# Twenty-two gated products handed to GpSimd in the last stage of a routed feed-forward kernel

### What is the reference?

```python
B, L, D = (1, 256, 128); E, H, G, K = (64, 32, 64, 16)   # used with two batches of 512 tokens
router_scores = softmax(xt @ Wr + br)
order = argsort(-router_scores, axis=0)                  # per expert, over all tokens
sorted_vals = take_along_axis(router_scores, order, axis=0)
group_score = sorted_vals.reshape(Tq, G, En).sum(axis=1) # groups of 64 in sorted order
_, top_flat = top_k(group_score.reshape(-1), Tq * K)     # the chosen groups
...
fs = where(mask, router_scores, 0.0)
fs = fs / (fs.sum(axis=-1, keepdims=True) + 1e-06)
up   = einsum('td,edh->teh', xt, Wup) + bup
gate = einsum('td,edh->teh', xt, Wgate) + bgate
h = silu(up) * gate * fs[:, :, None]
out = einsum('teh,ehd->td', h, Wdown) + fs @ bdown
```

### What does the change do?

LATE holds 22 units in place of 18, and UNITS 10 in place of 14. Fourteen late units, not ten, are made between the products of UNITS, up to two behind each. The up product of late unit 16 is placed before the spread of the group sums and its gate product behind it; the pairs that follow lie among the flags at other places and in other banks of PSUM. The product of silu and gate of the late units is made by GpSimd, in the order of the tail, once all of them are read out and the chosen scores of both halves are there; VectorE waits for each before it multiplies in the scores. More tiles that are free by then hold silu values.

```diff
--- before.py
+++ after.py
@@ -233,6 +233,7 @@
         fsr = sb("fsr", [P, 2, HALF], F32R)
         hgate = allgs[:, :].rearrange("p (e d) -> p e d", e=E0)
         hgateT = gsb[:, 0:2, :].rearrange("p a t -> p (a t)")
+        spare_slot = sb("spare_slot", [P, HALF])
         rden = sb("rden", [P, 2, TB])
         scale3 = sb("scale3", [P, 2, TB])
         fT = sb("fT", [P, T])
@@ -311,6 +312,7 @@
         late_gate_ps = sem("late_gate_ps")
         late_silu_done = sem("late_silu_done")
         late_gate_done = sem("late_gate_done")
+        late_product = sem("late_product")
         rT_low = sem("rT_low")
         rT_high = sem("rT_high")
         compared = sem("compared")
@@ -345,7 +347,7 @@
                 BY4+2 BT1 AS7+2 BZ0 BL1 BM0+1 AT6 BK4+1 BY5 BO2+1 BP2+1 BX1 BK5+1 AV6 BT2+1 BZ1+2 BL2 BO3+2 CY0+1 BM1+1 AT7
                 BP3+1 AO6+1 CQ0 AV7 AP6+2 BX2 BT3+1 BZ2 BL3 CS0 BY6+3 BM2 CY1 BO4 BK6 BP4+2 BX3+1 AO7+2 CQ1+1 BZ3 AP7+1 CT0
                 BM3 BO5 BP5+1 BT4+1 CV0 BY7 BL4 BK7 BT5+1 CS1+1 CY2+4 BX4+1 BL5+1 BZ4 CQ2 CO0+2 BM4 BX5+1 CP0+1 CT1+1 CY3+1
-                CV1 BO6 BZ5 BP6 CQ3+1 CS2 CS3 BT6+1 DY0+1 BL6+1 CO1 CY4 CT2+1 CP1 BM5 BX6 BO7 BP7 CV2 BZ6 DL0+1 CO2 DY1 BM6
+                CV1 BO6+2 BZ5 BP6 CQ3+1 CS2 CS3 BT6+1 DY0+1 BL6+1 CO1 CY4 CT2+1 CP1 BM5 BX6 BO7 BP7 CV2 BZ6 DL0+1 CO2 DY1 BM6
                 BT7 CP2 CY5 CT3 DL1 CQ4 BL7 CV3+1 DY2 CS4+2 CO3 CY6 BX7 DL2+1 CP3 CQ5 BZ7 CS5 CQ6 BM7 CT4 DY3 CS6 CV4+1
                 CY7+1 CT5 CQ7 CV5+1 CS7 CO4 CT6+1 CO5 DL3+1 CP4 CV6+1 CT7 CP5 CO6+1 CV7 CP6 DY4 CO7+1 DL4 CP7 DY5 DL5 DY6
                 DL6+2 DY7 DL7
@@ -412,9 +414,9 @@
             return (pW, pO)[j - 2][:, P:2 * P]
 
         TAIL = [(c, b) for b in range(2) for c in range(NC)]
-        LATE = [(c, 1) for c in range(NC)] + [(c, 0) for c in range(14, NC)]
+        LATE = [(c, b) for c in range(10, NC) for b in range(2)] + [(c, 1) for c in range(10)]
         UNITS = [(c, b) for c in range(NC) for b in range(2) if (c, b) not in LATE]
-        LATE_INSIDE, LATE_SORT = 10, 12
+        LATE_INSIDE, LATE_SORT = 14, 16
         LATE_ORDER = sorted(range(len(LATE)), key=lambda i: TAIL.index(LATE[i]))
         late_silu = [we[:, k * TB:(k + 1) * TB, :].rearrange("p e d -> p (e d)") for k in range(2)]
         late_silu += [w[:, :, :].rearrange("p i n -> p (i n)") for w in wT]
@@ -422,10 +424,12 @@
         late_silu += [t[:, 0:2, :, :].rearrange("p a b n -> p (a b n)") for t in (yT, o, oT)]
         late_silu += [qT[:, :, :, :].rearrange("p l a n -> p (l a n)")]
         late_silu += [t[:, :, :].rearrange("p a n -> p (a n)") for t in (sB, eB)]
+        late_silu += [rsc[:, :, :, :].rearrange("p j b e -> p (j b e)"), spare_slot[:, :]]
+        late_silu += [w[:, EC * 10:EC * 10 + HALF // EH, :].rearrange("p e h -> p (e h)") for w in (wup, wgate)]
         late_silu += [silu[:, k, :] for k in range(4)]
-        late_silu += [w[:, 0:HALF // EH, :].rearrange("p e h -> p (e h)") for w in (wup, wgate)]
+        late_silu += [fT[:, k * HALF:(k + 1) * HALF] for k in range(2)]
         LATE_BANKS = ((pO, pW), (pTA, pTB)) * (LATE_SORT // 2)
-        LATE_BANKS += ((pS1, pE1), (pTA, pTB), (pS1, pE1), (pTA, pTB), (pS1, pS0), (pTA, pE1))
+        LATE_BANKS += ((pS1, pE1), (pS0, pO), (pS1, pE1), (pTA, pTB), (pS1, pS0), (pTA, pE1))
 
         def bank_of_late_free(pe, i, which):
 
@@ -435,7 +439,7 @@
             if (i, which) == (LATE_SORT, 0):
                 pe.wait_ge(silu_done, len(UNITS))
                 pe.wait_ge(hg_done, len(UNITS))
-            if (i, which) == (LATE_SORT + 1, 0):
+            if (i, which) == (LATE_SORT + 3, 0):
                 pe.wait_ge(allgs_done, 3)
             for k in range(i - 1, -1, -1):
                 if LATE_BANKS[i][which] in LATE_BANKS[k]:
@@ -444,8 +448,7 @@
 
         def late_with(u):
 
-            i = u * LATE_INSIDE // len(UNITS)
-            return i if (u + 1) * LATE_INSIDE // len(UNITS) > i else None
+            return range(u * LATE_INSIDE // len(UNITS), (u + 1) * LATE_INSIDE // len(UNITS))
 
 
 
@@ -645,6 +648,13 @@
             pool.wait_ge(mask_done, 1)
             pool.wait_ge(fs_done, 2)
             nc.gpsimd.tensor_tensor(fs[:, :], gt[:, :], rT[:, :], ALU.mult).then_inc(fs_whole, 1)
+
+            pool.wait_ge(late_silu_done, len(LATE))
+            pool.wait_ge(late_gate_done, len(LATE))
+            pool.wait_ge(fs_done, 4)
+            for i in LATE_ORDER:
+                part = hidden_values(*LATE[i])
+                nc.gpsimd.tensor_tensor(part, late_silu[i], part, ALU.mult).then_inc(late_product, 1)
 
 
         @block.scalar
@@ -865,10 +875,11 @@
                 if u == 1:
                     for bank, of in SCORE_PARTS:
                         nc.scalar.activation(split_scores[:, 0, of], bank[:, of], ACT.Copy).then_inc(rT_high, 1)
-                if late_with(u) is not None:
-                    late_unit(late_with(u))
-            for i in range(LATE_INSIDE, LATE_SORT + 1):
+                for i in late_with(u):
+                    late_unit(i)
+            for i in range(LATE_INSIDE, LATE_SORT):
                 late_unit(i)
+            late_up(LATE_SORT)
             for part, (bank, at, n) in enumerate(((pTA, 0, 256), (pW, 256, 256), (pTB, 512, 512))):
                 act.wait_ge(allgs_ps, part + 1)
                 nc.scalar.activation(allgs[:, at:at + n], bank[:, 0:n], ACT.Copy).then_inc(allgs_done, 1)
@@ -881,6 +892,7 @@
                     nc.scalar.activation(larger_act[i - 1], larger_act[i - 1], ACT.Relu).then_inc(compared_act, 1)
             steps.wait()
             nc.scalar.activation(larger_act[BY_ACT - 1], larger_act[BY_ACT - 1], ACT.Relu).then_inc(compared_act, 1)
+            late_gate(LATE_SORT)
             late_unit(LATE_SORT + 1)
             late_unit(LATE_SORT + 2)
             late_up(LATE_SORT + 3)
@@ -1155,21 +1167,20 @@
             for u, (c, b) in enumerate(UNITS):
                 at_least(pe, silu_done, u - 1)
                 hidden_product(pS[u % 2][:, :], c, 0, b).then_inc(up_ps, 1)
-                if u == 0:
-                    continue
-                at_least(pe, hg_done, u - 1)
-                hidden_product(pE[u % 2][:, :], c, 1, b).then_inc(gate_ps, 1)
-                if late_with(u) is not None:
-                    late_unit(late_with(u))
+                if u > 0:
+                    at_least(pe, hg_done, u - 1)
+                    hidden_product(pE[u % 2][:, :], c, 1, b).then_inc(gate_ps, 1)
+                for i in late_with(u):
+                    late_unit(i)
             for i in range(LATE_INSIDE, LATE_SORT):
                 late_unit(i)
 
             def keep_warm(n, columns=HALF):
 
                 for _ in range(n):
-                    mm(pS[0][:, 0:columns], spare_values[:, 0:P], spare_values[:, 0:columns])
-
-            late_unit(LATE_SORT)
+                    mm(pTB[:, 0:columns], spare_values[:, 0:P], spare_values[:, 0:columns])
+
+            late_up(LATE_SORT)
             pe.wait_ge(late_silu_done, LATE_SORT)
             pe.wait_ge(late_gate_done, LATE_SORT)
             dg = diag.rearrange("p c q -> p (c q)")
@@ -1177,7 +1188,7 @@
                 pe.wait_ge(diag_done, part + 1)
                 mm(bank[:, 0:n], ones[:, 0:P], dg[:, at:at + n]).then_inc(allgs_ps, 1)
 
-            pe.wait_ge(hg_done, len(UNITS))
+            late_gate(LATE_SORT)
             for n, f in enumerate(FLAG_ORDER):
                 by_act = f - BY_VECTOR
                 if by_act < 0:
@@ -1191,15 +1202,17 @@
                     m = mm(pE0[:, c:c + 1], flags[:, k * P:(k + 1) * P], one_bf[:, :],
                            start=n == 0 and k == 0, stop=n == 2 * GH - 1 and k == TB - 1)
                 m.then_inc(counted, 1)
-                if n == 2:
+                if n == 1:
                     late_up(LATE_SORT + 1)
-                elif n == 5:
+                elif n == 3:
                     late_gate(LATE_SORT + 1)
-                elif n == 8:
+                elif n == 6:
                     late_up(LATE_SORT + 2)
                 elif n > 8:
+                    pe.wait_ge(allgs_done, 3)
                     keep_warm(1, 2 * P)
             keep_warm(2)
+            pe.wait_ge(late_gate_done, LATE_SORT + 2)
 
             pe.wait_ge(pick_vec, 1)
             mm(pO[:, 0:P], ones[:, 0:P], eq[:, 0:P]).then_inc(pick_ps, 1)
@@ -1648,22 +1661,14 @@
                                            scalar=rden[:, b, j:j + 1], in1=x[:, t, :],
                                            op0=ALU.mult, op1=ALU.add).then_inc(res_done, 1)
 
-            late_product = {}
             for u, (c, b) in enumerate(TAIL):
                 if (c, b) in LATE:
-                    steps.wait(late_product[c, b])
+                    dve.wait_ge(late_product, LATE_ORDER.index(LATE.index((c, b))) + 1)
                 dve.wait_ge(bc_ps, u + 1)
                 part = hidden_values(c, b)
                 v.tensor_tensor(part, BC[u % 4][:, :], part, ALU.mult).then_inc(h_done, 1)
```

(7 more changed lines are left out.)

### What did one profiled run look like?

How to read it: one execution, slowest core, us unless ns; L and a number is a source line. 1 busy time by engine, 2 the same in 40 slices (tenths; PEclk the granted TensorE clock), 3 DMA queues, 4 the chain that set the end, 5 groups by cost and what they waited for, 6 DMA issues and landing times.

```text
span 265.7 us, 4390 instructions
## 1 busy us (share of the span) xinstructions
PE 240.6 (91%) x1373; PEld 168.5 (63%) x1373; DVE 228.0 (86%) x545; ACT 150.2 (57%) x448; POOL 107.2 (40%) x84
## 2 busy tenths in 40 slices
PE   1899989789998999899999999999995999999996
PEld 0756646467685786668777743444442444999996
DVE  4676599999999999998779879999999858999981
ACT  4575644587788779688965675456564665000000
POOL 4685889989989959931119000000000001000000
PEclk9999999999999999999999999999999899999999
DMA  4369940000000000000000000000000000000101
GB/s 114 85 142 150 152 137 0 0 2 0 1 4 0 0 2 1 0 2 1 4 0 2 0 0 1 0 2 0 0 1 0 1 2 0 0 2 0 42 0 39
DMA packets 12408, 5.94 MB, mean 22 GB/s; under 512 B 3131, under 2 KB 11874, under 8 KB 12386
## 3 DMA queue, kind: packets, MB, share of 16 engines
q1 hardware_dynamic: 11662, 5.60, 11.3%
q10 hardware_dynamic: 724, 0.07, 0.2%
HBM read 5.14 MB, written 0.52 MB: 21 GB/s over the span
## 4 chain that ended last, share of the span: by engine, by line
PE 42%; DVE 26%; POOL 16%; issue 9%; ACT 4%; DMA 1%; SPq 1%; DVEq 0%; POOLq 0%; ACTq 0%
POOL products L617 8%; PE pE L1257 7%; DVE sorts L1520 7%; POOL products L607 7%; DVE sorts L1519 5%; PE pO L1020 3%; PE pS L998 2%; PE pO L1086 2%; DVE hg_low L1528 2%; PE pE L1008 2%; ACT allgs L800 2%; PE pS L1237 2%; DVE hg_high L1528 1%; PE pW L905 1%; PE pW L1043 1%
## 5 line engine op out<-in xcount | busy, mean ns | idle before, releaser
L607 POOL TENSOR_TENSOR products<-hg_low 128x2048 f32<-128x2048 f32 x8 | 36.1, 4514 | 4.9 <-ACT hg_low L761 4.8
L617 POOL TENSOR_TENSOR products<-eB,hg_low 128x2048 f32<-128x2048 f32 x8 | 36.0, 4510 | 0.0
L647 POOL TENSOR_TENSOR fs<-gt,rT 128x512 f32<-128x512 f32 x1 | 1.3, 1293 | 77.7 <-DVE fsr L1633 77.7
L1519 DVE TENSOR_TENSOR sorts<-sorts 128x256 f32<-128x256 f32 x47 | 19.9, 423 | 1.2
L800 ACT ACTIVATE allgs<-h,gex 128x128 f32<-128x128 f32 x64 | 20.2, 394 | 0.1
L1404 DVE TENSOR_REDUCE pE<-products 128x256 f32<-128x2048 f32 x8 | 18.3, 2289 | 1.8 <-POOL products L607 1.6
L1520 DVE TENSOR_TENSOR sorts<-sorts 128x256 f32<-128x256 f32 x47 | 19.7, 419 | 0.0
L1126 PE MATMUL pS<-yTD,w_up_gate 128*128 128x512 f32 x36 | 18.3, 599 | 0.3 <-issue 0.3
L1428 DVE TENSOR_REDUCE pE<-products 128x128 f32<-128x2048 f32 x8 | 18.3, 2284 | 0.1
L998 PE MATMUL pS<-hg_low,qT 128*128 128x512 f32 x32 | 17.6, 639 | 0.6 <-ACT qT L737 0.6
L1126 PE MATMUL pE<-yTD,w_up_gate 128*128 128x512 f32 x34 | 17.6, 600 | 0.6 <-DVE hg_low L1528 0.6
(11 more groups left out here) (362 smaller groups left out, 688.6 us busy)
## 6 DMA issues: line engine op xcount, KB each, us to landing
x_tok<-in_x SPq DMA_DIRECT2D x2, 256.0 KB, 3.6
we<-in_L_ffn_We SPq DMA_DIRECT2D x1, 512.0 KB
out<-allgs SPq DMA_DIRECT2D x1, 256.0 KB, 2.6
hg_low<-in_L_xattn_Wk SPq DMA_DIRECT2D x2, 64.0 KB, 3.1
hg_low<-in_L_xattn_Wq SPq DMA_DIRECT2D x2, 64.0 KB, 2.8
hg_low<-in_L_xattn_Wv SPq DMA_DIRECT2D x2, 64.0 KB, 2.9
hg_low<-in_L_xattn_Wo SPq DMA_DIRECT2D x2, 64.0 KB, 2.8
out<-allgs SPq DMA_DIRECT2D x1, 128.0 KB, 1.8
```

The source lines that it names most:

```text
L607: nc.gpsimd.tensor_tensor(prod[:, t % 2, :].rearrange("p (h g d) -> p h g d", h=H, g=H), q.unsqueeze(2).to_broadcast([P, H, H, HD]), k.uns ...
L617: nc.gpsimd.tensor_tensor(prov[:, t % 2, :].rearrange("p (h d g) -> p h d g", h=H, d=HD), w.unsqueeze(2).to_broadcast([P, H, HD, H]), v.un ...
L1519: steps.mark(v.tensor_tensor(dlo, lo, hi_back, ALU.max))
```

### How long did it take before?

| what | before |
|---|---|
| device time, median of 3 runs | 267.69 us (266.03 to 268.52) |
| profiled execution | 267.5 us, span 265.7 us |
| busy: TensorE, VectorE, ScalarE, GpSimd | 91%, 86%, 57%, 40% of the span |
| GpSimd busy after 150 us | 1.29 us, one instruction |
| 195 to 200 us (sort): TensorE, VectorE busy | 5.00, 4.83 of 5 us; granted clock 1.00 |
| 205 to 210 us (spread, first flags): TensorE, VectorE busy | 4.60, 3.99 of 5 us; granted clock 0.66 |
| 245 to 250 us (tail): TensorE, VectorE busy | 5.00, 5.00 of 5 us; granted clock 1.00 |

### Faster or slower?

New time over old: 0.9887, so faster.

The kernel after takes 264.15 us (median of 4 runs, 263.78 to 264.83), the kernel before beside it 267.77 us (266.03 to 268.52): a ratio of 0.9887, with a 95% interval of 0.9838 to 0.9936. The profiled execution took 263.78 us; its span is 262.0 us, against 265.7 before.

What follows compares the result with a forecast made beforehand. VectorE was taken to bound the sort and TensorE the tail, with TensorE's clock slowing the spread. The sum was 267.7 - 2.2 (sort) - 1.7 (spread) + 0.4 (tail) = 264.2 us, range 261.8 to 267.0.

Steps and rivals of the forecast that it cites:

- The sort: In the sort, paced by VectorE: taking four units from VectorE, at 0.55 us each, saves about 2.2 us.
- TensorE stayed ahead: Before the spread: TensorE ends near 201.5 us, ahead of group sums due at 202.85, so VectorE stays the limit, narrowly.
- The spread: At the spread of the group sums: idle time before it halves, the clock likelier holds, comparisons and counts follow 1.7 us sooner.
- The tail: In the tail, paced by TensorE at 1.12 us a unit: taking products off VectorE gives nothing.
- the charge of 0.4 us: In the tail: 0.4 us added because GpSimd's 22 products, at 1.3 to 1.35 us each, just meet TensorE's need.
- The way to slower: In the tail: GpSimd, sharing memory access, takes 1.6 us a product, time about 271 us; slower by over 1%: 0.08.

### Why was the prediction right, and where its reasons were not?

The forecast was 264.2 us; measured were 264.15 us against 267.77 us. The gain has two causes. The main one is the sort: VectorE finishes ten units there instead of fourteen, and that stretch went from 48.16 to 46.06 us, which is 2.10 us less. The rest of the 3.6 us between the medians, some 1.5 us, is TensorE's clock. In the profiled execution of the kernel before it fell at the spread of the group sums (granted clock 0.66 from 205 to 210 us); in none of the four of the kernel after did it fall.

**The sort: right.** Four units less for VectorE, at 0.55 us each, were to give 2.2 us; it was 2.10. All five profiled executions with fourteen units in the sort needed 48.15 to 48.18 us for it, whatever their clock and whichever engine made the late products, and all five with ten needed 46.03 to 46.06, also with the 22 late products back on VectorE. With both gaps of TensorE filled and the clock at 1.000, the kernel before still took 265.99 us: filling gaps can't buy this part. TensorE stayed ahead, as forecast, and waited 1.81 us for the group sums.

**The spread: the size was near, the reason only half right.** The step was: the idle time ahead of the spread is halved, so the clock holds, and that gives some 1.7 us. The idle time fell by a third only (2.68 to 1.81 us), since TensorE was done at 201.03 us and not at 201.5. The clock held, and from the spread to the counts it gave 1.39 us (9.33 against 7.94). The forecast let the comparisons follow the end of all three matmuls; VectorE begins them behind the first two, and so only 0.84 us sooner (2.40 against 1.56 us after the spread began), and the counts end 0.54 us closer behind the comparisons (1.69 against 1.15 us).

The idle time does not decide by itself. The kernel before, with only its late products moved to GpSimd, idled 2.69 us there and kept its full clock in one execution; the kernel before idled 2.68 us and lost it. With the gap of the kernel after made long again (2.51 us, a product cut to 16 columns) the clock fell in one of four executions. So the 1.4 us are not saved in each execution: the chance of losing them is. In the executions of the kernel before that held 1.000 (265.77 to 266.21 us) there was nothing to gain here.

The Trainium skill, "TensorE: Matmul & The Clock Gate", Part 1, says that the clock passes at half or full rate by how busy the engine has been, and that the watch is free-running: it does not begin anew with the kernel. The trace agrees on the two rates: 256 columns of the spread took 0.86 us (206.79 - 205.93) in the profiled execution of the kernel before and 0.44 us (203.78 - 203.34) in that of the kernel after, at 1.2 and 2.4 GHz. That the same program falls in one execution and not in the next fits a free-running watch, but no run here tests it.

**A term that was missing.** The two spare matmuls at about 110 us were in the diff and not in the sum. Without them the kernel after fell to 0.994 in 6 of 12 executions, which took 265.37 to 267.14 us; the profiled one had a granted clock of 0.69 from 110 to 115 us and reached the sort 1.55 us later. The kernel before with them alone still fell in 7 of 12; with the spread's gap filled alone in 6 of 10; with both in none of 12. So one filling leaves the falls of the other place. Where the clock fell in the slowest executions of the kernel before (mean clock 0.987 to 0.974) no trace shows; it stays open.

**Luck.** The sum had put all of the clock at the spread, as if each execution of the kernel before fell there once. But that kernel takes 265.8 to 272.7 us by its mean granted clock; its median of 267.77 us over four executions happens to lie near the profiled one (267.5 us), and over 35 and 19 others it was 267.40 and 268.63. And the errors of the terms cancel: the sort gave 0.1 and the spread 0.3 us less than forecast, the tail some 0.55 us more.

**Where the pairs stand: nothing.** With the old places among the flags, all else as after, the kernel took 263.83 us.

**The tail: right that it gives nothing; the charge of 0.4 us was not due.** TensorE paces it at 1.12 us a unit. With GpSimd's products alone in the kernel before, the ratio was 0.9996 (0.995 to 1.0043), and the tail of the kernel after is 0.16 us shorter than before. GpSimd was reckoned at 1.3 to 1.35 us a product and just in time; its 22 products start 1.23 us apart ((251.55 - 225.66) / 21), and the last ends at 252.87, 1.55 us before VectorE takes it at 254.42. What reads as 1.28 to 1.32 us is longer than the step from one to the next.

**The way to slower did not come.** GpSimd was to be held up by VectorE to 1.6 us a product. It was not: 1.23 us apart beside a working VectorE, and 1.29 us for the single one. The two engines do seem to collide elsewhere: at 18 us four small instructions of VectorE took 2.59 us in the execution in which a product of GpSimd began 0.44 us after the first of them, and 1.11 us where it began 0.86 us after. The Trainium skill, "GPSIMD Engine Reference", section 4.1, has VectorE as the place for elementwise products of two inputs, GpSimd being about half as fast. The trace agrees on the ratio (1.23 against VectorE's 0.60 us) and not on the choice in this kernel: with the 22 products back on VectorE the kernel took 265.38 us, and its tail 1.17 us more. VectorE had room for 18 there, GpSimd was idle. So handing over gains nothing in the tail; it is what allows four more units to leave the sort without giving back 1.17 of the 2.10 us.

### What carries over to other kernels?

Work is best taken from the engine that sets the pace of a stretch and put where another engine is idle; moving it within a stretch that a third engine paces gives nothing, and an engine that is busy throughout a stretch need not be the one that sets its time. Where the runs of a kernel scatter, sort them by mean granted clock before explaining a median: compare the executions at full clock for what the work costs, and count the others for what the gaps cost. Executions at full clock can still differ, here by up to 1.2 us, so compare their traces stretch by stretch too. If filling one gap changes nothing, look for a second one: here either alone left the median within the noise, and with both the clock fell in none of 12 executions.

### What was not expected of the hardware?

That the clock was lost, in a profiled execution, behind a wait for VectorE as short as 0.72 us, while three profiled executions with the same wait kept it; and that two spare matmuls (0.60 us) ahead of it ended that: the kernel after fell in 6 of 12 executions without them and in none of 4 with them. And a fall costs more than the gap: the span of the execution that fell there was 263.6 us against 262.0.
